# A convolution phase on Trainium2: bias as rows of the expansion, two chunks per accumulation, layernorm sums on ACT, shared PSUM banks

## The chip, the core and the metric

The kernel runs on one core of one Trainium2 chip. The metric is device time in microseconds (us) of one execution, all phases together. The engines are PE (TensorE), DVE (VectorE), ACT (ScalarE), POOL (GpSimd) and SP (SyncE, which here only issues DMAs). ACT issues DMAs too, on a queue of its own.

## The reference

The whole program is a convolution block, an attention block and an expert block. The change touches only the first part:

```python
def _path(x, w1, b1, ..., w3, b3, g3, be3, m3, v3):      # 32 paths, C = 64, D = 4
    h = relu(bn(einsum('nhwc,cd->nhwd', x, w1) + b1))
    h = relu(bn(conv3x3(h, w2) + b2))
    return relu(bn(einsum('nhwd,dc->nhwc', h, w3) + b3))
t1 = relu(paths.sum(axis=0) + x)                          # x is (8, 56, 56, 64)
z = layernorm(t1)                                         # no gain or offset of its own
q, k, v = z @ W_qkv.T                                     # input of the attention
```

The batch norms are folded into scales and biases. With the folded weights the expansion is relu(w3 h + b3) for 32 x 64 = 2048 channels, summed over the 32 paths.

## The kernel before, in words

`conv_phase` works through 8 images of 7 tiles, 56 tiles of 448 pixels (`PIX`). All engines run a program written out by hand, in step through semaphores. Names with an index t + k belong to a tile k ahead; a tile goes through the stages over several turns of the loop.

For each tile, PE computes the 1x1 reduction of tile t+3 (L435), then the expansion of tile t (`expand`, L458): 16 chunks of 128 channels, each one matmul of 72 rows x 448 pixels into one of two PSUM banks `psE`. The 72 rows are the 8 values of a pair of paths in nine products of bf16 parts, since h2 and w3 are each split in three. Between the chunks PE does the nine taps of the 3x3 convolution of tile t+2 (L445, at chunks 4 to 12), the fold of tile t-1 (`to_tokens`, L475: four products that add the two halves of the 128 rows of `acc` and turn them into token order), the transposes of z (L485) and the projections (L492, L496) of tile t-2, and the transposes of a sort that shares DVE (L237).

DVE takes each chunk out of PSUM. Chunk 0 is L761, chunks 1 to 15 are L765, each `max(psE, -b3) + acc`, and the sum of all biases is added at chunk 0 (L761). PE may be at most two chunks ahead. Between the chunks DVE does one half step of the sort at chunks 4 to 12 (L190 to L205), and the layernorm of tile t-1 (L687 to L720). It also makes the parts of h2 of tile t+1: `rest` (L740) ahead of chunk 0 and `last_part` (L745) ahead of chunk 3.

ACT does the relu of the convolutions (L542, L548), the parts (L550, L554), t1 (L571), the square root (L576), the moves of z and of q, k, v out of PSUM (L580 to L595), and two groups of DMAs: `store_parts` (L558) writes the parts of tile t+1 to DRAM once DVE's `last_part` is through, and `stack_parts` (L565) reads them back with nine DMAs of 8 x 16 rows into the stack of 72 rows that the expansion of tile t+1 multiplies. In ACT's order t1's relu and the move of z stand between the two.

SP stores q, k, v and t1 and loads the x of the next image, in this order, waiting for each.

These two lines tie a tile to the next: PE begins the expansion when all nine DMAs have landed, and ACT reads back when the store has landed.

```python
pe.wait_ge(stacked[t], 16 * 9 * (n + 1))                 # expand, ahead of chunk 0
act.wait_ge(parts_out[t], 16 * (n + 1))                  # stack_parts, ahead of its nine DMAs
```

Of the kernel before, what the change touches and what calls it, by code (L numbers as in the profile page):

```python
# [7 lines left out]
F32 = mybir.dt.float32  # L9
# [7 lines left out]
PATHS, DP = 32, 4  # L17
# [223 lines left out]
def conv_phase(nc, io, t1_dram, q_dram, kpad_dram, vpad_dram, sorted_dram):  # L241
# [3 lines left out]
    with ExitStack() as ctx:  # L245
# [23 lines left out]
        bn3 = sb("c_bn3", [128, 5, CHUNKS])  # L269
# [3 lines left out]
        s3 = sb("c_s3", [128, CHUNKS])  # L273
        b3 = sb("c_b3", [128, CHUNKS])
        sumb3 = sb("c_sumb3", [128, 1])
# [14 lines left out]
        acc = sb("acc", [128, 3, PIX])  # L290
        usum = sb("usum", [TOK, SUB, C])
        t1 = sb("t1", [TOK, TILES, SUB, C])
        cen = sb("cen", [TOK, SUB, C])
        sq = sb("sq", [TOK, SUB, C])
        z = sb("z", [TOK, TILES, SUB, C])
        stat = sb("stat", [TOK, TILES, 6, SUB])
# [35 lines left out]
        ln_step = sem("ln_step"); var_done = sem("var_done"); std_done = sem("std_done"); z_done = sem("z_done")  # L332
# [13 lines left out]
        parts_out = [sem(f"parts_out{t}") for t in range(TILES)]; w3_out = sem("w3_out")  # L346

        parts_dram = nc.dram_tensor("scratch_parts", [3, 128, 3, PIX], BF16, kind="Internal").ap()
        w3_dram = nc.dram_tensor("scratch_w3", [128, 3, 2 * C], BF16, kind="Internal").ap()
        w3_in = sem("w3_in"); part_done = [sem(f"part_done{k}") for k in range(2)]; rest_done = sem("rest_done"); split_done = sem("split_done")  # L350
# [3 lines left out]
        with nc.Block() as block:  # L354
            @block.sync
            def _(sp):
                loads = [(ident[:], io["ident"]), (pathmask[:], io["pathmask"]), (fold[:], io["fold"]),
                         (w1[:], io["w1"]), (w2c[:], io["w2"]), (w3c[:], io["w3"]),
                         (bn1[:], io["bn1"]), (bn2[:], io["bn2"]), (bn3[:], io["bn3"]), (bn3e[:], io["bn3e"]),
# [58 lines left out]
            @block.gpsimd  # L418
            def _(pool):
                pool.memset(zero[:], 0.0).then_inc(zero_set, 1)  # L420
                pool.memset(h1[:], 0.0).then_inc(zero_set, 1)

            @block.tensor
            def _(pe):
# [4 lines left out]
                pe.wait_ge(w3_in, 16 * 9)  # L429
# [22 lines left out]

                def expand(n, t, taps, others):
                    g = n * TILES + t
                    pe.wait_ge(stacked[t], 16 * 9 * (n + 1))
                    for c in range(CHUNKS):
                        wait(pe, stt_done, g * CHUNKS + c - 1)
                        pe.matmul(psE[c % 2][:, 0:PIX], w3[:, c, :], stack[SLOT[t]][:, c, :],  # L458
# [5 lines left out]
                        if c in others:  # L464
                            others[c]()
# [1557 lines left out]
```

## Time and profile before

| | us |
|---|---|
| runs of the kernel: median of 3 (lowest to highest) | 6679.88 (6672.78 to 6698.05) |
| profiled execution, its own time | 6678.68 |
| span of its profile, first to last instruction | 6677.0 |
| busy over the span: PE, DVE, ACT, POOL | 3300.1, 3314.2, 1279.8, 3235.9 |
| mean granted TensorE clock, share of full | 0.626 |
| DVE's first expansion instruction of the first and of the last tile, start | 146.9, 1486.6 |

The shares of busy time mix seven phases. The convolution is the first, and under a quarter of the span; the change leaves the rest of the program as it was. So the views are read for the stretch up to about 1520 us alone. Rows of a timeline give the start, the length, the engine and the line, and in brackets how long the engine was idle ahead of it and what ended that.

### The profile page before, as it was taken

Reading aid. Unit: us, or ns where it says so; the run is one execution under the profiler, and the core shown is the slowest. Engines: PE = TensorE matmul, PEld = TensorE weight load, DVE = VectorE, ACT = ScalarE, POOL = GpSimd, SP = SyncE. Lnnn points to the kernel's source line nnn. Section 1 sums busy time; section 2 is a strip of 40 time slices with the busy share of each in tenths; the row PEclk is TensorE's granted clock in tenths of the full one; section 3 lists DMA queues with packets and bytes.
Section 4 is the critical chain, followed back from the end, with each engine's and each line's share of the span. In section 5 each row is a group of like instructions: output and inputs, shape, how many; then the busy total and the mean of one; then the engine's idle time right before and its main releaser. Section 6 shows DMA issues by size and latency. Waiting matters only on the chain. (4 is left out here: it accounts for less than half of the span.)

```text
span 6677.0 us, 61674 instructions
## 1 busy us (share of the span) xinstructions
PE 3300.1 (49%) x16144; PEld 2324.1 (35%) x16144; DVE 3314.2 (50%) x4660; ACT 1279.8 (19%) x4613; POOL 3235.9 (48%) x2863
## 2 busy tenths in 40 slices
PE   2788778867888888845444300752222222222000
PEld 0344443436777777734333200431111111111000
DVE  4989889855776666634999200321111111111129
ACT  0122212214555555521000000110000000000000
POOL 0000000003444444414888777677777777777546
PEclk9877888866787777755555555555555555555555
DMA  6455555542222222233000100221111111111125
GB/s 137 79 84 86 86 83 86 86 74 66 65 67 63 65 66 62 60 95 83 8 8 8 20 8 2 79 60 32 32 32 32 32 32 32 31 31 28 25 71 203
DMA packets 557933, 384.50 MB, mean 58 GB/s; under 512 B 377084, under 2 KB 511004, under 8 KB 554884
## 3 DMA queue, kind: packets, MB, share of 16 engines
q1 hardware_dynamic: 357884, 237.32, 13.3%
q10 hardware_dynamic: 115304, 116.29, 9.3%
q0 software_dynamic: 84640, 29.72, 4.7%
q8 instruction: 37, 0.61, 0.0%
q14 instruction: 68, 0.56, 0.0%
HBM read 235.05 MB, written 147.68 MB: 57 GB/s over the span
## 5 line engine op out<-in xcount | busy, mean ns | idle before, releaser
L1457 POOL DMA_INDIRECT e_row<-scratch_table,e_edge x2048 | 2234.4, 1091 | 704.7 <-issue 670.9
L1635 PE MATMUL f_psY<-f_w,f_hid 128*128 128x64 f32 x1568 | 347.3, 423 | 1837.2 <-ACT f_hid L1586 1837.2
L1635 PEld LDWEIGHTS f_psY<-f_w,f_hid 128*128 128x128 f32 x1568 | 338.1, 332 | 1912.0 <-ACT f_hid L1586 1788.1
L907 POOL MEMSET a_wproj<- 128x128 f32 x1 | 0.2, 204 | 1523.5 <-POOLq L137 1523.5
L1537 DVE TENSOR_TENSOR e_e<-e_row,e_b 128x512 f32<-128x512 f32 x16 | 11.2, 698 | 1323.5 <-DMA e_row<-scratch_table,e_edge 1323.2
L914 POOL TENSOR_TENSOR q_exp<-q,a_spreadmask 64x1792 f32<-64x1792 f32 x112 | 362.7, 3238 | 620.1 <-DMA q<-scratch_q 603.9
L765 DVE SCALAR_TENSOR_TENSOR acc<-psE,c_b,acc 128x448 f32<-128x448 f32 x840 | 569.5, 678 | 105.5 <-PE psE L458 88.6
L1495 DVE TENSOR_TENSOR i_hot<-i_iota,i_digit 128x1024 bf16<-128x1024 f32 x512 | 581.4, 1209 | 9.3 <-DMA i_before<-in_before 9.3
L1024 ACT ACTIVATE prob<-psS,low 128x100 f32<-128x100 f32 x1568 | 513.0, 364 | 347.2 <-DVE low L1068 346.8
L962 PE MATMUL psS<-keys,q_exp 84*128 84x100 f32 x3136 | 507.3, 335 | 145.8 <-POOL q_exp L914 145.6
L962 PEld LDWEIGHTS psS<-keys,q_exp 84*128 84x128 f32 x3136 | 485.0, 247 | 165.3 <-issue 159.2
L458 PE MATMUL psE<-stack,c_w 72*128 72x448 bf16 x896 | 386.3, 449 | 312.7 <-DVE acc L765 183.6
L445 PE MATMUL psH<-h,c_w 128*128 128x448 f32 x1008 | 531.3, 615 | 0.9 <-ACT h L548 0.9
L1618 PE MATMUL f_psH<-i_hot 128*128 128x128 bf16 x2048 | 264.8, 311 | 326.6 <-DVE i_hot L1495 326.6
L1594 ACT ACTIVATE e_weight<-e_drop 128x1024 f32<-128x1024 f32 x16 | 16.9, 1056 | 1850.7 <-DVE e_drop L1550 1850.7
L1024 ACT ACTIVATION_READ_ACCUMULATOR prob<-psS,low 128x1 f32 x1568 | 356.1, 227 | 0.0
L1630 PE MATMUL f_psH<-f_z,f_w 64*128 64x512 f32 x392 | 352.4, 1077 | 2.3 <-DVE i_posi L1513 2.3
L986 PE MATMUL psO<-prob_t,val 100*64 100x128 f32 x3136 | 346.1, 346 | 0.9 <-issue 0.9
L458 PEld LDWEIGHTS psE<-stack,c_w 72*128 72x128 bf16 x896 | 96.2, 112 | 684.9 <-DVE acc L765 479.2
L1618 PEld LDWEIGHTS f_psH<-i_hot 128*128 128x128 bf16 x2048 | 197.3, 141 | 394.0 <-DVE i_hot L1495 394.0
L986 PEld LDWEIGHTS psO<-prob_t,val 100*64 100x64 f32 x3136 | 314.6, 178 | 22.0 <-issue 14.7
L1068 DVE TENSOR_REDUCE low<-psS 128x5 f32<-128x500 f32 x336 | 215.1, 643 | 209.6 <-PE psS L962 208.7
(271 smaller groups left out, 5262.4 us busy)
## 6 DMA issues: line engine op xcount, KB each, us to landing
stack<-scratch_parts ACTq DMA_DIRECT2D x504, 112.0 KB
val<-scratch_vpad SPq DMA_DIRECT2D x1120, 35.0 KB
e_row<-scratch_table,e_edge POOLq DMA_INDIRECT x2048
scratch_y<-f_y ACTq DMA_DIRECT2D x49, 512.0 KB
g_y<-scratch_y SPq DMA_DIRECT2D x28, 896.0 KB, 4.9
scratch_state<-e_state SPq DMA_DIRECT2D x16, 1536.0 KB, 6.0
scratch_parts<-h2p ACTq DMA_DIRECT2D x56, 336.0 KB, 2.2
keys<-scratch_kpad SPq DMA_DIRECT2D x112, 155.0 KB
```

What stands on the lines that cost most here:

```text
L445: m = pe.matmul(psH2[:, 0:PIX].rearrange("p (y x) -> p y x", x=W), w2[:, tap, :], h1[:, ROWS * t + dy:ROWS * (t + 1) + dy, dx:dx + W], sta ...
L458: pe.matmul(psE[c % 2][:, 0:PIX], w3[:, c, :], stack[SLOT[t]][:, c, :], start=True, stop=True).then_inc(e_ready, 1)
L765: dve.scalar_tensor_tensor(acc[:, SLOT[t]], psE[c % 2][:, 0:PIX], b3[:, c:c + 1], acc[:, SLOT[t]], ALU.max, ALU.add).then_inc(stt_done, 1)
L914: pool.tensor_tensor(q_exp[par][0:C], q[par][:].rearrange("c (b m) -> c b m", m=QB).unsqueeze(2).to_broadcast([C, BLOCKS, HEADS, QB]), spr ...
L962: m = pe.matmul(psS[bank][:, (blk - a) * KEYS:(blk - a + 1) * KEYS], q_exp[par][:, blk].rearrange("k h m -> k (h m)"), keys[par][:].rearra ...
L986: m = pe.matmul(psO[part][half * C:(half + 1) * C, (blk - a) * 128:(blk - a + 1) * 128], val[par][:, half * HALF + blk, :], prob_t[:, half ...
L1024: m = act.activation(prob[par][:, blk * KEYS:(blk + 1) * KEYS], psS[bank][:, (blk - a) * KEYS:(blk - a + 1) * KEYS], ACT.Exp, bias=low[par ...
L1457: pool.indirect_dma_start(out=row[s][:, f, :], out_offset=None, in_=table_dram, in_offset=bass.IndirectOffsetOnAxis(ap=edge[s][:, 0, f:f + ...
L1495: m = dve.tensor_tensor(hot[g % 2][d][:], iota[:].unsqueeze(1).to_broadcast([128, HOT, 128]), digit[par][:, d, g * HOT:(g + 1) * HOT].unsq ...
L1618: m = pe.matmul(psC, hot[g % 2][1][:, c, :], hot[g % 2][0][:, c, :], start=False, stop=False)
L1630: pe.matmul(psH[e][:], w1[:, e, :], z[par][:], start=True, stop=True).then_inc(hid_ready, 1)
L1635: m = pe.matmul(psY[par][:, j, e * C:(e + 1) * C], hid[e][:, j * 128:(j + 1) * 128], w2[:, e, :], start=True, stop=True)
```

## The change

- The bias b3 becomes three more rows of `w3` (its bf16 parts) against three rows of ones in each stack, so an expansion matmul has 75 rows. POOL sets the ones once; the bias rows go through DRAM once.
- `psE` becomes two pairs of banks. PE writes two chunks (a "duo") into a pair, and DVE takes both with one instruction of 896 elements: L788 for duo 0 (`max(psE, 0)`) and L791 for duos 1 to 7. `acc` holds both chunks of a duo apart, so the fold has eight products in place of four (L493), each pair accumulated in PSUM.
- Layernorm: ACT's relu of t1 is four instructions of 64 elements that also give the sums (L595), ACT squares with sums (L603, `squares`) and scales to z (L613, `normalise`), four instructions each. DVE keeps the residual sum and three operations on 112x4 elements, and gets a fourth small one (L746).
- The transposes of z share the bank of q and k, those of the sort the bank of the fold and v, with waits for each other's readers.
- Orders: `last_part` comes ahead of duo 1, sort steps belong to duos 2 to 6, the transposes of z to chunk 3. On ACT `normalise` of tile t-2 stands ahead of the second part, `squares` behind the stack's DMAs, `h2_relu` ahead of q, k, v.

```diff
-STACK = 9 * 2 * DP
-REST_AT, LAST_PART_AT = 0, 3
-SORT_SLOTS = (4, 5, 6, 7, 8, 9, 10, 11, 12)
+PARTS = 9 * 2 * DP
+STACK = PARTS + 3
+DUOS = CHUNKS // 2
+REST_AT, LAST_PART_AT = 0, 1
+LN_AT = (1, 3, 5, 7)
+SORT_SLOTS = (5, 6, 7, 8, 9, 10, 11, 12, 13)
...
-FOLD_AT, TURN_AT, PROJECT_AT = 0, 2, 13
+FOLD_AT, TURN_AT, PROJECT_AT = 0, 3, 13
...
-        psT = ps("psT", [128, 512])
-        psE = [ps(f"psE{i}", [128, 512]) for i in range(2)]
-        psTurn = ps("psTurn", [128, 512])
+        psE = [ctx.enter_context(nc.psum_tensor(f"psE{i}", [128, 2, 512], F32)) for i in range(2)]
+        psT = psQK
+        psTurn = psFV
...
@@ expand (PE)
-                        wait(pe, stt_done, g * CHUNKS + c - 1)
-                        pe.matmul(psE[c % 2][:, 0:PIX], w3[:, c, :], stack[SLOT[t]][:, c, :],
-                                  start=True, stop=True).then_inc(e_ready, 1)
+                        duo, half = divmod(c, 2)
+                        if half == 0:
+                            wait(pe, stt_done, g * DUOS + duo - 1)
+                        m = pe.matmul(psE[duo % 2][:, half, 0:PIX], w3[:, c, :], stack[SLOT[t]][:, c, :], start=True, stop=True)
+                        if half == 1:
+                            m.then_inc(e_ready, 1)
@@ to_tokens (PE)
-                        m = pe.matmul(psF[0:TOK, s * C:(s + 1) * C], acc[:, SLOT[t], s * TOK:(s + 1) * TOK], fold[:],
-                                      start=True, stop=True)
+                        for half in range(2):
+                            m = pe.matmul(psF[0:TOK, s * C:(s + 1) * C], acc[:, SLOT[t], half, s * TOK:(s + 1) * TOK], fold[:],
+                                          start=(half == 0), stop=(half == 1))
@@ relu (ACT)
-                    act.activation(t1[:, t], usum[:], ACT.Relu).then_inc(t1_done, 1)
+                    for s in range(SUB):
+                        m = act.activation(t1[:, t, s], usum[:, s], ACT.Relu, accum_out=stat[:, t, 0, s:s + 1])
+                    m.then_inc(t1_done, 1)
@@ squares, normalise (ACT, new)
+                        m = act.activation(sq[:, s], t1[:, t, s], ACT.Square, bias=stat[:, t, 1, s:s + 1], accum_out=stat[:, t, 2, s:s + 1])
...
+                        m = act.activation(z[:, t, s], t1[:, t, s], ACT.Identity, bias=stat[:, t, 6, s:s + 1], scale=stat[:, t, 5, s:s + 1])
@@ tile (DVE)
-                            dve.scalar_tensor_tensor(acc[:, SLOT[t]], psE[c % 2][:, 0:PIX], b3[:, c:c + 1], acc[:, SLOT[t]],
-                                                     ALU.max, ALU.add).then_inc(stt_done, 1)
+                            dve.wait_ge(stt_done, g * DUOS + duo)
+                            dve.scalar_tensor_tensor(acc[:, SLOT[t]], e, 0.0, acc[:, SLOT[t]], ALU.max, ALU.add).then_inc(stt_done, 1)
-                        if c % 2 == 0 and c >= 2 or c >= 14:
-                            if pending:
-                                pending.pop(0)()
+                        if duo in LN_AT and pending:
+                            pending.pop(0)()
```

The order on PE at the start of a tile, before: chunk 0, the fold of the tile before, chunks 1 and 2, the transposes of z.

```order
L435 MATMUL psH<-x_ch,c_w 128x448 [waits h1_done,x_loaded2]
L458 MATMUL psE<-stack,c_w 128x448 [waits stt_done,stacked6]
L475 MATMUL psFV<-c_fold,acc 112x64 [waits v_done,u_done,stt_done]
L475 MATMUL psFV<-c_fold,acc 112x64 x3
L458 MATMUL psE<-stack,c_w 128x448 [waits stt_done] x2
L485 MATMUL psT<-c_ident,z 64x112 [waits z_done,zt_done]
L485 MATMUL psT<-c_ident,z 64x112 x3
```

The same place now:

```order
L443 MATMUL psH<-x_ch,c_w 128x448 [waits h1_done,x_loaded2]
L470 MATMUL psE<-stack,c_w 128x448 [waits stt_done,stacked6]
L493 MATMUL psFV<-c_fold,acc 112x64 [waits v_done,u_done,stt_done]
L493 MATMUL psFV<-c_fold,acc 112x64 x7
L470 MATMUL psE<-stack,c_w 128x448
L470 MATMUL psE<-stack,c_w 128x448 [waits stt_done]
L470 MATMUL psE<-stack,c_w 128x448
L504 MATMUL psQK<-c_ident,z 64x112 [waits z_done,qk_done]
```

The fold still stands behind chunk 0, has twice the products, and chunk 1, without which DVE cannot begin the duo, stands behind it.

DVE at the turn from one tile to the next, before:

```order
L765 SCALAR_TENSOR_TENSOR acc<-psE,c_b,acc 128x448 [waits stt_done,e_ready]
L716 RECIPROCAL stat<-stat 112x4 [waits std_done]
L720 TENSOR_TENSOR z<-cen,stat 112x256 [waits ln_step]
L740 TENSOR_TENSOR h2r<-h,h2p 128x448 [waits split_done,part_done0]
L761 TENSOR_SCALAR acc<-psE,c_b,c_sumb 128x448 [waits e_ready]
L765 SCALAR_TENSOR_TENSOR acc<-psE,c_b,acc 128x448 [waits stt_done,e_ready] x2
L687 TENSOR_TENSOR usum<-psFV,x_tok 112x256 [waits f_ready]
L745 TENSOR_TENSOR h2p<-h2r,h2p 128x448 [waits part_done1]
```

And now:

```order
L791 SCALAR_TENSOR_TENSOR acc<-psE,acc 128x896 [waits stt_done,e_ready] x2
L744 RECIPROCAL stat<-stat 112x4 [waits std_done]
L746 TENSOR_TENSOR stat<-stat 112x4 [waits ln_step]
L766 TENSOR_TENSOR h2r<-h,h2p 128x448 [waits split_done,part_done0]
L788 TENSOR_SCALAR acc<-psE 128x896 [waits e_ready]
L771 TENSOR_TENSOR h2p<-h2r,h2p 128x448 [waits part_done1]
L791 SCALAR_TENSOR_TENSOR acc<-psE,acc 128x896 [waits stt_done,e_ready]
L731 TENSOR_TENSOR usum<-psFV,x_tok 112x256 [waits f_ready]
```

`last_part` (L745, now L771) now has one expansion instruction ahead of it in the tile, and the residual sum (`usum`) one more behind it.

ACT from the store of the parts to the reading of the stack and on, now (before, the two rows at L595 were one of 112x256, and those at L603 were not there):

```order
L581 DMA scratch_parts<-h2p 128x1344 [waits split_done]
L595 ACTIVATE t,stat<-usum 112x64 [waits u_done,t1_stored1]
L595 ACTIVATE t,stat<-usum 112x64 x3
L618 ACTIVATE z_ch<-psQK 64x448 [waits zt_ready]
L588 DMA stack<-scratch_parts 8x16x448 [waits parts_out3]
L588 DMA stack<-scratch_parts 8x16x448 x8
L603 ACTIVATE sq,stat<-t,stat 112x64 [waits squared,meaned]
L603 ACTIVATE sq,stat<-t,stat 112x64 x3
```

Everything that ACT does ahead of L588 puts off the reading of the stack.

## Rows read from the trace of the kernel before

**Rows 1.** The page's first line.
```profile
span 6677.0 us, 61674 instructions
```

**Rows 2.** DVE's first expansion instruction of each tile, all 56, by its line.
```profile
L761 DVE TENSOR_SCALAR acc<-psE,c_b,c_sumb x56: 736/743/745, 146.9 to 1486.6; 128x448 f32<-128x448 f32 x56
```

**Rows 3.** Windows: the 48 tiles with sort steps, then seven without.
```profile
core 0: us, PE busy (x) PEld busy (x) DVE busy (x) ACT busy (x) POOL busy (x), PEclk, DMA share, GB/s
146.93:1319.88 1172.95, 930.27 (x2974) 462.32 (x2974) 1052.00 (x1660) 232.18 (x516) 0.00 (x0) 0.81 0.51 84
1319.88:1486.58 166.70, 118.04 (x384) 62.09 (x384) 98.20 (x189) 30.89 (x71) 0.00 (x0) 0.69 0.50 83
```

**Rows 4.** Groups of lines on DVE, 200 to 1190 us: busy us, mean ns.
```profile
L197 DVE TENSOR_TENSOR sort_key<-sort_other 128x1024 f32<-128x1024 f32 x64 | 77.8, 1216 | 0.0
...
L740 DVE TENSOR_TENSOR h2r<-h,h2p 128x448 f32<-128x448 f32 x40 | 24.7, 618 | 0.0
```

**Rows 5.** Timeline inside a tile with a sort step at each chunk.
```profile
1018.39 0.68 DVE L765 SCALAR_TENSOR_TENSOR acc<-psE,c_b,acc 128x448 f32<-128x448 f32 x1
1018.98 0.41 DVE L700 TENSOR_TENSOR cen<-t,stat 112x256 f32<-112x256 f32 x1
...
1019.32 1.22 DVE L197 TENSOR_TENSOR sort_key<-sort_other 128x1024 f32<-128x1024 f32 x1
...
1020.45 0.68 DVE L765 SCALAR_TENSOR_TENSOR acc<-psE,c_b,acc 128x448 f32<-128x448 f32 x1
```

**Rows 6.** Timeline of the same tile, from the end of the one before.
```profile
1002.67 0.68 DVE L765 SCALAR_TENSOR_TENSOR acc<-psE,c_b,acc 128x448 f32<-128x448 f32 x1 [0.87 <-PE psE L458]
...
1004.72 0.56 PE L458 MATMUL psE<-stack,c_w 72*128 72x448 bf16 x1
...
1005.07 1.62 PE L475 MATMUL psFV<-c_fold,acc 128*112 128x64 f32 x8
...
1005.32 0.74 DVE L761 TENSOR_SCALAR acc<-psE,c_b,c_sumb 128x448 f32<-128x448 f32 x1
...
1007.11 1.47 DVE L765 SCALAR_TENSOR_TENSOR acc<-psE,c_b,acc 128x448 f32<-128x448 f32 x2 [1.04 <-PE psE L458]
...
1009.47 0.34 ACTq L558 DMA_DIRECT2D scratch_parts<-h2p  x1
...
1011.69 3.34 ACTq L565 DMA_DIRECT2D stack<-scratch_parts  x9
...
1027.80 0.51 SPq L392 DMA_DIRECT2D scratch_q<-qk  x1
```

**Rows 7.** Windows of the same tile: clock, DMA share, GB/s end each row.
```profile
1004.72:1011.69 6.97, 6.78 (x23) 3.84 (x22) 5.72 (x10) 2.03 (x4) 0.00 (x0) 0.59 0.47 121
...
1023.00:1025.50 2.50, 1.55 (x5) 0.64 (x6) 2.50 (x4) 0.00 (x0) 0.00 (x0) 1.00 0.51 69
1025.50:1027.80 2.30, 2.00 (x12) 1.20 (x11) 2.19 (x5) 1.47 (x4) 0.00 (x0) 0.94 0.01 1
```

**Rows 8.** Timeline of a tile without sort steps.
```profile
1390.83 0.56 PE L458 MATMUL psE<-stack,c_w 72*128 72x448 bf16 x1 [7.78 <-DMA stack<-scratch_parts]
...
1397.81 3.32 ACTq L565 DMA_DIRECT2D stack<-scratch_parts  x9
...
1408.37 0.50 SPq L392 DMA_DIRECT2D scratch_q<-qk  x1
```

**Rows 9.** Timeline: first read of a stack, then the expansion that waited; three tiles.
```profile
425.55 1.78 ACTq L565 DMA_DIRECT2D stack<-scratch_parts  x5
...
443.95 0.55 PE L458 MATMUL psE<-stack,c_w 72*128 72x448 bf16 x1 [5.27 <-DMA stack<-scratch_parts]
...
571.23 1.78 ACTq L565 DMA_DIRECT2D stack<-scratch_parts  x5
...
586.03 0.55 PE L458 MATMUL psE<-stack,c_w 72*128 72x448 bf16 x1 [1.35 <-DMA stack<-scratch_parts]
...
1412.91 0.55 PE L458 MATMUL psE<-stack,c_w 72*128 72x448 bf16 x1 [3.81 <-DMA stack<-scratch_parts]
```

**Rows 10.** Timeline of ACT in the attention phase: instructions with a sum.
```profile
1700.87 0.34 ACT L1024 ACTIVATE prob<-psS,low 128x100 f32<-128x100 f32 x1 [4.71 <-DVE low L1068]
1701.11 0.19 ACT L1024 ACTIVATION_READ_ACCUMULATOR prob<-psS,low 128x1 f32 x1
1701.20 0.34 ACT L1024 ACTIVATE prob<-psS,low 128x100 f32<-128x100 f32 x1
```

**Rows 11.** Timeline of ACT in a tile: t1's relu, z's move.
```profile
1010.00 0.42 ACT L571 ACTIVATE t<-usum 112x256 f32<-112x256 f32 x1 [3.98 <-DVE h2p L745]
...
1010.33 0.52 ACT L580 ACTIVATE z_ch<-psT 64x448 f32<-64x448 f32 x1
```

More of the change, by code:

```diff
@@ L2 @@
+from collections import Counter
 from contextlib import ExitStack
@@ L421, in _ @@
                 pool.memset(h1[:], 0.0).then_inc(zero_set, 1)
+                pool.wait_ge(zero_set, 2)
+                for k, a in enumerate(stack):
+                    wait(pool, ones_set, k)
+                    pool.memset(a[64:STACK], 1.0).then_inc(ones_set, 1)
             @block.tensor
@@ L451, in conv3 @@
                     return [lambda tap=tap: one(tap) for tap in range(9)]
+                issued = Counter()
                 def expand(n, t, taps, others):
@@ L462, in expand @@
                         if (g, c) in turn_at:
+                            wait(pe, u_done, issued["folds"])
+                            wait(pe, v_done, issued["values"])
                             sort.turn(pe, psTurn, ident, *turn_at.pop((g, c)))
+                            issued["rounds"] += 1
                         if c in others:
@@ L481, in z_to_channels @@
                     pe.wait_ge(z_done, g + 1)
-                    wait(pe, zt_done, g)
+                    wait(pe, qk_done, g)
                     pe.sem_inc(passed, 1)
@@ L490, in project @@
                     pe.wait_ge(zt_done, g + 1)
-                    wait(pe, qk_done, g)
                     pe.matmul(psQK[:, 0:PIX], wqkv[:, 0:128], z_ch[:, t], start=True, stop=True).then_inc(qkv_ready, 1)
                     wait(pe, v_done, g)
-                    pe.wait_ge(u_done, min(g + 2, N * TILES))
+                    pe.wait_ge(u_done, issued["folds"])
+                    wait(pe, turn_done, issued["rounds"])
                     for s in range(SUB):
@@ L498, in project @@
                     m.then_inc(qkv_ready, 1)
+                    issued["values"] += 1
                 def image(n, first, last):
@@ L600, in image @@
                             h1_relu(*ahead(n, t, 3))
+                        if not (first and t <= 1):
+                            normalise(*ahead(n, t, -2))
                         if not (last and t + 1 >= TILES):
@@ L609, in image @@
                             stack_parts(*ahead(n, t, 1))
+                        if not (first and t == 0):
+                            squares(*ahead(n, t, -1))
+                        if not (last and t + 2 >= TILES):
+                            h2_relu(*ahead(n, t, 2))
                         if not (first and t <= 1):
                             qkv(*ahead(n, t, -2), first)
-                        if not (last and t + 2 >= TILES):
-                            h2_relu(*ahead(n, t, 2))
                         if not (first and t == 0):
-                            layernorm(*ahead(n, t, -1))
+                            deviation(*ahead(n, t, -1))
                 for t in range(3):
@@ L628, in _ @@
                 image(N - 1, False, True)
+                normalise(N - 1, TILES - 2)
                 turned(N - 1, TILES - 2)
                 relu(N - 1, TILES - 1, False)
+                squares(N - 1, TILES - 1)
                 qkv(N - 1, TILES - 2, False)
-                layernorm(N - 1, TILES - 1)
+                deviation(N - 1, TILES - 1)
+                normalise(N - 1, TILES - 1)
                 turned(N - 1, TILES - 1)
@@ L716, in inverse @@
                         dve.reciprocal(st(5), st(4)).then_inc(ln_step, 1)
-                    def scale():
-                        dve.wait_ge(ln_step, at(6))
-                        dve.tensor_tensor(z[:, t], cen[:], bc(5), ALU.mult).then_inc(z_done, 1)
-                    return [residual, total, minus_mean, center, square, squares, variance, inverse, scale]
+                        dve.wait_ge(ln_step, base + g + 1)
+                        dve.tensor_tensor(st(6), st(1), st(5), ALU.mult).then_inc(scaled, 1)
+                    return [residual, minus_mean, variance, inverse]
                 dve.wait_ge(edges_in, 48)
@@ L1958, in host_layout @@
         "bn1": bn("1"), "bn2": bn("2"),
-        "bn3": f(np.stack([conv(k + "3").reshape(CHUNKS, 128).T for k in ("B", "G", "Be", "M", "V")], axis=1)),
+        "bn3t": f(np.stack([conv(k + "3").reshape(CHUNKS, 128) for k in ("B", "G", "Be", "M", "V")], axis=1)),
         "bn3e": f(np.stack([np.repeat(conv(k + "3"), DP, axis=0) for k in ("G", "V")], axis=1)),
```

102 lines of the change are left out of this document (51 added, 51 removed).

## The prediction

> **What bounds the kernel now.** I read the windows first, because the shares of the whole page mix seven phases. The change is confined to the convolution, whose 56 tiles start between 146.9 and 1486.6 us [rows 2] of a span of 6677.0 [rows 1]. The 48 tiles that carry sort steps take 1172.95 us, 24.44 each, with DVE busy 90% of the time; the seven behind them take 166.70 us, 23.81 each, with DVE busy only 59% [rows 3]. Dropping the sort freed DVE and gave almost nothing back. So a second thing close under DVE sets a tile's length, and the timeline names it: without sort steps PE stands 7.78 us idle until the stack's DMAs land [rows 8].
>
> That second thing is a loop from tile to tile, and I call it the **stack loop**. It has three terms. From the start of chunk 0 on PE to DVE's first expansion instruction: 1004.72 to 1005.32, 0.60 us. From there to the first read of the next stack, 1005.32 to 1011.69, 6.37 us [rows 6]. From that read until the next chunk 0 can start, T. For the seven tiles without sort, T = 23.81 - 0.60 - 6.37 = 16.84 us. The single tiles scatter: 1397.81 to 1412.91 is 15.1, 571.23 to 586.03 is 14.8, 425.55 to 443.95 is 18.4 [rows 8, 9].
>
> T is longer than the load itself. In the tile of rows 6 the DMA share falls to 0.01 from 1025.5 on [rows 7], so its load took 13.8 us at most; there SP's stores start only at 1027.80 [rows 6]. Where PE waits, they start under the load: 1408.37 is 10.6 us behind its first read [rows 8]. The early start of SP's traffic (q, k, v, x, t1) costs the load some 3 us.
>
> In the tile of rows 6 DVE is the bound: starts of instructions follow each other by 0.59 us behind an expansion (18.39 to 18.98), 0.34 behind a layernorm operation, 1.13 behind a sort half step [rows 5].
>
> **The change on DVE, priced.** From 448 to 1024 elements a DVE instruction grows by 1216 - 618 ns [rows 4], 1.04 ns an element. So an expansion over a duo occupies 0.59 + 0.47 = 1.06 us. Before: 16 x 0.59 = 9.4 us a tile; now 8 x 1.06 = 8.5. Five layernorm operations leave (total, center, square, squares, scale), 5 x 0.34 = 1.7 us, and a small one comes. With fewer waits between neighbours that is some 3 us less work for DVE. But DVE cannot start a tile until chunk 1, which stands behind the fold. Chunk 1 reached DVE 2.39 us behind chunk 0 (1004.72 to 1007.11), of which the fold of eight instructions is 1.62 [rows 6]. I take the doubled fold at 2 x 1.62, because the clock in that stretch is 0.59 on average, that is mostly the 1.2 GHz level [rows 7], and stays there after a wait for the stack. Then DVE's first instruction starts 2.39 + 1.62 = 4.01 us behind chunk 0, not 0.60.
>
> If DVE alone set the tile, its length would be: from the first expansion to the last duo's start 7 x 1.06 + 9 x 1.13 of sort + about 0.5 last part + 0.35 residual + 0.3 small ones = 18.7; the last duo 1.14; then the fold 3.24, chunk 1 and the hop 0.7. Together 23.8 us, against 25.2 for such a tile now. The moved bias costs nothing in the matmul: 448 columns pass whether the rows are 72 or 75.
>
> **The change in the stack loop.** First term: 4.01 (was 0.60). Second term: first expansion 1.06, last part 0.53 to the next start, duo 1 1.06, residual 0.42 and a hop, together 3.1 until ACT may begin t1's relu. That is now four instructions with a sum. ACT starts such pairs 0.33 us apart at 100 elements (1700.87 to 1701.20) [rows 10]; for 64 elements I take 0.30, so 1.2 us plus the last one's end. Then z's move, 0.52 [rows 11], and a hop: 5.05 us from the first expansion to the first read of the stack. The store no longer decides: issued at 1.8, it lands as before 2.2 us later (1009.47 to 1011.69) [rows 6], at 4.0. So the second term falls by 1.3 us, because the last part moved up. Third term: DVE reaches duo 4's end about 12 us into the tile, PE projects then, ACT moves h2, q and k, and SP's first store starts at about 15.5, 10.5 us behind the first read. That is the pattern of rows 8 in every tile, so T = 16.84 everywhere.
>
> Loop: 4.01 + 5.05 + 16.84 = **25.9 us**. It exceeds DVE's 23.8, so it sets the tile. The loop's two first terms are worse by 9.06 - 6.97 = 2.1 us. What DVE gains is hidden under the load.
>
> The four relus are where a page speaks against the change. By the rows above they cost 1.2 us. The Trainium skill (VectorE: DVE Perf Modes, the errata-adjusted cycle table) gives ScalarE 224 cycles plus one an element at 1.2 GHz for a source in SBUF, paid by every instruction, and advises large tiles. By it, and with the reading of the sum added in full, the four would take about 1.9 us, and the sum would come out 38 us higher. The rows decide, since they show the pairs overlapping.
>
> **The other edits.** `squares` waits for duo 3 (about 8.7 us in), stands behind the nine DMA issues (until 8.5) and is done about 10.2; what queues behind it, h2's relu, waits for the ninth tap until about 13 anyway. DVE needs the squares at duo 5 (15.4). `normalise` (four times about 0.2 us) stands ahead of the second part; both end well before the stack lands in a loop-bound tile. Shared banks: a sort transpose waits for the residual and v, a projection for the sort's copies; these are done in the tile before or two duos earlier. If not, some tiles lose up to 1 us, and DVE has 2 us in hand. These I cost at nothing under the stack loop; if the cover goes, they count for DVE. At the start of the phase one more DMA stands behind the others: 0 to 5 us, I take 1. At the end the longer fold and the four-fold instructions run bare: 2 us.
>
> **The sum.** 48 x (25.90 - 24.44) = 70; 7 x (25.90 - 23.81) = 15; edges 3. That is +88 us on the profiled execution's 6678.68, so 6766. That execution lies 1.2 us under the median of the runs, 6679.88; I leave the difference. About 0.5% (33 us) is what a measurement of this kernel can tell from no change, so 6647 to 6713 counts as the same.
>
> **The rivals.**
> 1. *The load stays short.* T is 14.8 us (the short one of rows 9) instead of 16.84. Then loop (23.86) and DVE (23.8) are level: 48 x -0.6, plus 3 at the edges, about 6654; up to T = 15.8 the time stays under 6713. For it: T scatters by 3.6 us from tile to tile with a cause that I do not know. Against: the mean of seven tiles. Chance 0.20.
> 2. *DVE's release counts: faster.* PE keeps the full clock through the fold, whose added half then costs 0.8 us, and SP's stores do not slow the load (13.8). The loop is 3.2 + 5.05 + 13.8 = 22.0, DVE's tile 23.0: 48 x -1.4, 7 x -0.8, about 6608. It decides below T = 14.7. For it: DVE is at 90% in 48 tiles. Against: the share of DMA in rows 8's pattern, and that the added half of the fold starts right behind a wait. Chance 0.14.
> 3. *The duo saves nothing.* Across two banks an instruction takes 2 x 0.68 us and the DVE tile becomes about 25.4. Still under the loop, so the time is the forecast's; the page then shows DVE's work unchanged. It counts as part of the forecast.
> 4. *The load gets longer still*, T = 18.4 as in rows 9, because now x's loads collide too: loop 27.5, 48 x 3.0 + 7 x 3.7 + 3 = +173, 6852. Chance 0.08.
>
> **How the numbers follow.** The forecast, stack loop with T between 15.8 and 18: 0.58; with rival 4 slower has 0.66. Same 0.20, faster 0.14. Likeliest is 6766. The range leaves out the lower half of rival 2 and the upper end of rival 4: 6640 to 6835. It takes in the other relu price (+38) and fold prices from 0.8 to 1.62 (-45).
>
> **What would show it.** In the changed trace: PE's chunk 0 preceded by idle time ended by the stack's DMA in nearly all 56 tiles, also those with sort; fold near 3.2 us and DVE's first expansion about 4 us behind chunk 0; expansions of 896 elements at about 1.14 us; the first read about 5 us behind the first expansion; SP's q store about 10 us behind that; DVE busy near 80% of a tile; tiles about 25.9 us. Wrong if few tiles wait for the stack, if T is under 14.7, or if the tiles shorten while DVE stays above 85%.

## The result, and the profile after

| | before | after |
|---|---|---|
| median of the runs (lowest to highest), us | 6688.97 (6672.78 to 6701.66), 4 runs | 6785.81 (6773.34 to 6802.61), 4 runs |
| profiled execution / its span | 6678.68 / 6677.0 | 6779.98 / 6778.2 |
| a tile with sort steps (48) / without (7) | 24.44 / 23.81 | 25.97 / 25.85 |

The ratio is 1.0148, interval 1.0113 to 1.0183: slower by 1.5%, or 97 us. The forecast was 6766, slower.

The page's first line and its busy times, after (before: [rows 1]):

```profile
span 6778.2 us, 62626 instructions
...
PE 3312.8 (49%) x16592; PEld 2419.6 (36%) x16592; DVE 3133.2 (46%) x3990; ACT 1481.8 (22%) x5677; POOL 3276.7 (48%) x2866
```

DVE has 181 us less to do than before and the kernel is 101 us longer. The windows of the 48 tiles with sort steps and of the seven without (after; columns as in [rows 3]):

```profile
145.36:1391.98 1246.62, 940.75 (x3365) 549.04 (x3364) 896.96 (x1089) 401.24 (x1409) 0.00 (x0) 0.75 0.50 79
1391.98:1572.92 180.94, 122.47 (x439) 71.40 (x438) 72.47 (x104) 55.45 (x204) 0.00 (x0) 0.71 0.49 74
```

Over both stretches the tiles grew from 1339.65 to 1427.56 us, +88: 1.60 us in each of 55. They start 1.6 us sooner (145.36 for 146.93), and the other 15 us of the 101 lie behind the last tile's start. Runs of one kernel differ by up to 29 us, so I read nothing into those 15. DVE is now busy for 72% of a tile with sort steps, where it was 90%, and the tiles with and without sort have the same length. Something else sets both. The list of waits names it: first after (200 to 1390 us: total, times, longest), then before (200 to 1300 us).

```profile
DVE acc L788 <- PE psE L470: 279.9, 45, 11.1
PEld psE L470 <- DMA stack<-scratch_parts: 273.1, 46, 9.0
PE psE L470 <- DMA stack<-scratch_parts: 236.5, 45, 8.2
```

```profile
PE psE L458 <- DMA stack<-scratch_parts: 52.5, 28, 5.3
DVE acc L761 <- PE psE L458: 27.4, 20, 3.9
```

PE's wait for the stack rose from 52.5 us to 236.5, and DVE inherits it with the fold on top, 279.9 us ahead of its first expansion instruction. One of the longer tiles on the timeline, 27.05 us from one first expansion of DVE to the next:

```profile
1050.11 1.09 DVE L788 TENSOR_SCALAR acc<-psE 128x896 f32<-128x896 f32 x1 [4.70 <-PE psE L470]
1051.64 1.08 DVE L791 SCALAR_TENSOR_TENSOR acc<-psE,acc 128x896 f32<-128x896 f32 x1
...
1051.76 0.35 ACTq L581 DMA_DIRECT2D scratch_parts<-h2p  x1
...
1053.09 0.26 ACT L595 ACTIVATE t<-usum 112x64 f32<-112x64 f32 x1 [4.09 <-DVE usum L731]
...
1053.35 0.24 ACT L595 ACTIVATE t<-usum 112x64 f32<-112x64 f32 x1
...
1054.06 0.52 ACT L618 ACTIVATE z_ch<-psQK 64x448 f32<-64x448 f32 x1
...
1055.02 3.59 ACTq L588 DMA_DIRECT2D stack<-scratch_parts  x9
...
1065.86 0.51 SPq L396 DMA_DIRECT2D scratch_q<-qk  x1
...
1073.29 0.55 PE L470 MATMUL psE<-stack,c_w 75*128 75x448 bf16 x1 [6.67 <-DMA stack<-scratch_parts]
1073.63 3.11 PE L493 MATMUL psFV<-c_fold,acc 128*112 128x64 f32 x16
...
1077.16 1.09 DVE L788 TENSOR_SCALAR acc<-psE 128x896 f32<-128x896 f32 x1 [6.74 <-PE psE L470]
```

The loop's three terms stand there one behind another: chunk 0 at 1073.29 to DVE's first expansion at 1077.16, 3.87 us (0.60 in [rows 6]); first expansion to first read, 1050.11 to 1055.02, here 4.91; first read to chunk 0, 18.27. The means over all tiles, in us; in brackets, in how many PE stood idle for more than 0.15 us until the stack landed:

| | chunk 0 to DVE | DVE to first read | T | tile |
|---|---|---|---|---|
| before, with sort (31 of 48 wait) | 0.73 | 6.3 | 17.4 | 24.44 |
| before, without (all 7 wait) | 0.59 | 6.5 | 16.75 | 23.81 |
| forecast | 4.01 | 5.05 | 16.84 | 25.90 |
| after, with sort (47 of 48 wait) | 3.87 | 4.29 | 17.80 | 25.97 |
| after, without (all 7 wait) | 3.87 | 3.95 | 18.03 | 25.85 |

Where a tile doesn't wait, its T holds other waits too; over the 31 tiles of the kernel before that do, T is 17.2. Most of those waits are short: 12 of the 48 are over 1.5 us, after 47 are. So before the loop stood level with DVE, and now it stands clear above.

### The profile page after: what moved, and what is told of

Read it like the earlier page. It is cut to its first block and busy times, and to the rows that moved or that the text cites. A ratio compares the mean times of both kernels' runs of the same rounds, so it can differ in the third digit from the quotient of the medians.

```text
span 6778.2 us, 62626 instructions
## 1 busy us (share of the span) xinstructions
PE 3312.8 (49%) x16592; PEld 2419.6 (36%) x16592; DVE 3133.2 (46%) x3990; ACT 1481.8 (22%) x5677; POOL 3276.7 (48%) x2866
## 5 line engine op out<-in xcount | busy, mean ns | idle before, releaser
L470 PE MATMUL psE<-stack,c_w 75*128 75x448 bf16 x896 | 363.3, 445 | 372.9 <-DMA stack<-scratch_parts 321.3
L791 DVE SCALAR_TENSOR_TENSOR acc<-psE,acc 128x896 f32<-128x896 f32 x392 | 424.6, 1083 | 58.2 <-PE psE L470 51.5
L1610 ACT ACTIVATE f_hid<-f_psH,f_b 128x512 f32<-128x512 f32 x196 | 129.6, 688 | 944.2 <-PE f_psH L1654 903.8
```

The costliest lines, as they stand in the source:

```text
L470: m = pe.matmul(psE[duo % 2][:, half, 0:PIX], w3[:, c, :], stack[SLOT[t]][:, c, :], start=True, stop=True)
L791: dve.scalar_tensor_tensor(acc[:, SLOT[t]], e, 0.0, acc[:, SLOT[t]], ALU.max, ALU.add).then_inc(stt_done, 1)
```

## The experiments

The theory: the loop over the stack sets the tile, the doubled fold, with chunk 1 behind it, lengthened it by some 3.3 us, the earlier last part shortened it by 2, and SP's traffic accounts for 3 us of T. Rivals: DVE is the bound after all; or ACT's new work delays the read; or T is the load's own length.

### Does the fold set the tile, and is DVE free?

`e1_half_fold` folds only the first chunk of each duo and leaves the second out of the sum:

```diff
-                        for half in range(2):
-                            m = pe.matmul(psF[...], acc[:, SLOT[t], half, ...], fold[:], start=(half == 0), stop=(half == 1))
+                        m = pe.matmul(psF[...], acc[:, SLOT[t], 0, ...], fold[:], start=True, stop=True)
```

> The changed kernel with a fold of four products in place of eight: the sum over paths leaves out every second chunk. Stack loop: the first expansion instruction of a tile on DVE starts 2.3 us behind chunk 0 in place of 3.87, the load's length stays, so a tile takes 24.4 us in place of 25.96: 88 us less, about 6698. Rival (the queues of the DMA engines are full, and a tile takes what its traffic takes): the load gets longer by what the fold gives back, and the time stays at 6786.

`e2_dve_pad` keeps the fold and gives DVE one more instruction of 896 elements in every tile:

```diff
+                        if duo == 6:
+                            constant = ident[:].unsqueeze(1).to_broadcast([128, 7, 128])
+                            dve.tensor_tensor(spare[:], constant, constant, ALU.add)
```

> The changed kernel with one more DVE instruction of 896 elements (about 1.08 us) ahead of duo 6 in every tile. Stack loop: it fits in DVE's idle time, the tile stays within 0.2 us of 25.96 and the time within 12 us of 6786. Rival (DVE sets the tile): 1 us a tile, 56 us, 6842.

Measured: without the second half of the fold 6685.56 us, ratio to before 0.9982 (0.9958 to 1.0007); chunk 0 to DVE fell to 2.39 us and the tile with sort to 24.55. With the added instruction 6793.98, ratio 1.0155 (1.0120 to 1.0189), tile 26.04. The groups of DVE's lines of that kernel, 200 to 1190 us (busy, mean ns, idle ahead):

```profile
L792 DVE TENSOR_SCALAR acc<-psE 128x896 f32<-128x896 f32 x38 | 41.5, 1091 | 200.4 <-PE psE L471 200.4
L787 DVE TENSOR_TENSOR spare<-c_ident 128x896 f32<-128x896 f32 x38 | 41.0, 1078 | 0.0
```

41 us of work went in, and the idle time in front of the first expansion gave up 34 of them (234.4 us in the changed kernel over the same stretch, 200.4 here). The added half of the fold is worth as much as the whole gap to before. The loop of `e1_half_fold` is not that of before, though: its terms are 2.39, 4.16 and 18.0 us with sort, so a dearer first term and a longer T stand against the cheaper second one. DVE's work costs next to nothing. Both as the theory has it.

### Is T SP's doing?

`e3_sp_late`: SP's stores and loads of a tile wait until the stack of the next has landed, so no store of q, k, v or t1 and no load of x runs beside the stack's reads. `e4_before_sp_late` is the same edit in the kernel before.

```diff
+                    if not (last and t + 3 >= TILES):
+                        m, u = ahead(n, t, 3)
+                        sp.wait_ge(stacked[u], 16 * 9 * (m + 1))
+                        sp.sem_inc(passed, 1)
                     sp.wait_ge(qk_done, g + 1)
```

> The changed kernel, but SP waits with q, k, v (and so with x and t1 behind them) until the stack of the tile that loads then has landed. If SP's traffic lengthens the load: T falls from 17.85 to about 13.8 us, the loop to 21.9, and DVE and the fold become the bound at about 23.4 us a tile: 140 us less, about 6645, which is under the kernel before. Rival (the load is slow by itself, or because the shared rows of DRAM are): T stays near 17 and the time at 6786 or above, since the stores come later.

> The kernel before with the same wait on SP. If SP's traffic lengthens the load: the seven tiles without sort fall from 23.81 to about 21 us, the 13 sort tiles that wait for their stack lose 2 to 3 us each, the others stay: 45 to 55 us less, about 6640. Rival: no change, 6689.

Both missed: 6793.01 us, ratio 1.0162 (1.0126 to 1.0198), and 6720.57, ratio 1.0041 (1.0015 to 1.0067). T stayed: 17.7 with sort and 17.5 without in `e3_sp_late`, 17.5 and 17.4 in `e4_before_sp_late`. The packets bear out that the edit does what it should: in 54 of 55 loads of `e3_sp_late`, and in all 55 of `e4_before_sp_late`, none of SP's data moves beside the stack's. A tile of `e3_sp_late` on the timeline, and its windows (PEclk, DMA share and GB/s end each row):

```profile
1062.84 3.56 ACTq L592 DMA_DIRECT2D stack<-scratch_parts  x9
...
1078.66 0.56 PE L474 MATMUL psE<-stack,c_w 75*128 75x448 bf16 x1 [4.78 <-DMA stack<-scratch_parts]
...
1078.84 0.49 SPq L400 DMA_DIRECT2D scratch_q<-qk  x1
```

```profile
1064.84:1066.84 2.00, 1.37 (x6) 0.70 (x6) 2.00 (x4) 0.34 (x2) 0.00 (x0) 1.00 0.58 68
...
1074.84:1076.84 2.00, 0.00 (x0) 0.00 (x0) 1.90 (x3) 0.00 (x0) 0.00 (x0) 0.50 0.53 78
1076.84:1077.84 1.00, 0.00 (x0) 0.00 (x0) 0.71 (x3) 0.76 (x3) 0.00 (x0) 0.50 0.17 22
1077.84:1078.84 1.00, 0.18 (x1) 0.10 (x1) 0.00 (x0) 1.00 (x4) 0.00 (x0) 0.50 0.00 0
```

With nothing of SP's beside it the load still moves data for 14 us at a flat share of 0.53 to 0.58, as if its engines could take no more. The data ends in the window that ends at 1077.84, and chunk 0 starts about 0.9 us behind the last packet. Over the 54 waiting tiles of the changed kernel that gap is 0.8 to 2.0 us, 1.4 in the mean: it runs to the last update of the stack's semaphore, and chunk 0 follows 0.05 us behind that. So "the load took 13.8 us at most" was wrong twice: the end of the DMA share is not the landing (in that tile of before the stack landed 15.2 us behind its first read), and it was one of the shorter loads, 17.0 us to the landing in the mean. SP's traffic is not what the mean T is made of.

The two runs don't take SP's traffic away, they move it beside the store of the parts. There it costs something: in `e4_before_sp_late` a store lands 3.1 us behind its issue in the mean with sort, before 2.3, the second term grows to 7.2 us and the tile with sort to 25.33. So SP's traffic can slow this loop, but through the store. Why T scatters from 14.5 to 20 us from tile to tile stays open; the tile's place in the image says little about it (means of 17.1 to 19.0 by place).

### Can the fold and the relus be got out of the loop?

`e5_fold_late` moves the fold behind chunk 3, the residual and the sort steps later with it, and the reads ahead of t1's relu:

```diff
-LN_AT = (1, 3, 5, 7)
-SORT_SLOTS = (5, 6, 7, 8, 9, 10, 11, 12, 13)
-FOLD_AT, TURN_AT, PROJECT_AT = 0, 3, 13
+LN_AT = (2, 3, 5, 7)
+SORT_SLOTS = (6, 7, 8, 9, 10, 11, 12, 13, 14)
+FOLD_AT, TURN_AT, PROJECT_AT = 3, 4, 13
@@ ACT's order (of the edit only the new place is shown)
+                            stack_parts(*ahead(n, t, 1))      # was behind relu and turned
```

> The changed kernel with the fold behind chunk 3 (duos 0 and 1 come first), the residual sum behind duo 2, sort steps one slot later, and ACT's reading of the stack ahead of t1's relu. Stack loop: DVE starts 0.9 us behind chunk 0, the first read stays 3.9 behind that, the load stays at 17.8: a tile of 22.6 us, about 3.3 us less, 180 us in all, near 6605 and under the kernel before. Rival (DVE and ACT set the tile, the fold is only where the wait shows): the fold's time comes back later in the tile and the time stays above 6740.

Measured 6674.15, ratio 0.9965 (0.9941 to 0.9989): the fold's cost is gone, the rest of the expected gain is not. The first term fell to 1.3 us. The second rose (4.68 us with sort): the last part now waits for the second part on ACT, which stands behind `normalise`, so the store starts 1.65 to 3.1 us into the tile, where it was 1.65 in every tile. The reads ahead of t1's relu could gain nothing, since in the changed kernel too they start 0.02 us behind the store's landing. And T came out at 18.3 with sort and 18.5 without, for 17.8 and 18.0.

`f1_ln_alone` is the other half: the kernel before with the layernorm's new split alone (relu with sums, squares and scaling on ACT, in ACT's new order; five small instructions left on DVE), one chunk at a time, fold undoubled, the transposes of z at chunk 3.

```diff
-                    act.activation(t1[:, t], usum[:], ACT.Relu).then_inc(t1_done, 1)
+                    for s in range(SUB):
+                        m = act.activation(t1[:, t, s], usum[:, s], ACT.Relu, accum_out=stat[:, t, 0, s:s + 1])
...
-                    return [residual, total, minus_mean, center, square, squares, variance, inverse, scale]
+                    return [residual, minus_mean, variance, inverse]
...
-                        if c % 2 == 0 and c >= 2 or c >= 14:
+                        if c in (2, 6, 11, 15):
```

> The kernel before with the layernorm part of the change alone: sums, squares and scaling on ACT, in ACT's new order. It takes 1.7 us a tile from DVE. If the loop already held the tiles of the kernel before (0.6 + 6.4 + 17.3 = 24.3 against 24.4 measured), nothing is gained: 6680 to 6700. Rival (DVE at 90% busy was the bound): 1 us a tile of the 48 with sort, 6640. Second rival (the instructions on ACT put off the reading of the stack): 40 us more, 6730.

Measured 6678.98, ratio 0.9974 (0.9949 to 1.0000). DVE's five dropped operations buy nothing to speak of, because the kernel before already stood at its own loop: 0.6 + 6.5 + 17.2 = 24.3 us in the tiles with sort of this run, against 24.44 in the kernel before. 27 of the 48 tiles with sort now wait for the stack for more than 1.5 us; 12 did before.

### Is T the way the load is spread?

The share of 0.57 points at engines, not bytes. Each of the nine DMAs has 8 partitions. `e7_wide` reads the same bytes, in the same rows of 896 B, with three DMAs of 24 partitions (w3's rows are laid out to match, and PE waits for three landings; both left out here):

```diff
-                        for i in range(3):
-                            at = (3 * j + i) * HC
-                            act.dma_start(stack[SLOT[t]][at:at + HC], by_chunk(parts_dram[SLOT[t], :, i])).then_inc(stacked[t], 16)
+                        act.dma_start(stack[SLOT[t]][3 * HC * j:3 * HC * (j + 1)],
+                                      parts_dram[SLOT[t]].rearrange("(c k) i x -> (k i) c x", c=CHUNKS)).then_inc(stacked[t], 16)
```

> The changed kernel with the stack's rows in another order, so that three DMAs of 24 partitions read it in place of nine of 8; bytes and result are the same. If the load's own length is what the loop waits for (it moves on few of the 16 DMA engines; its share is 0.57): 24 rows spread over more engines, T falls from 17.8 to about 12.5, the loop to 20.6, and the fold with DVE becomes the bound at 23.3 to 23.8 us a tile: 130 us less, near 6650. Rival (DRAM or the common traffic sets the load's pace): T stays above 16 and the time above 6750.

Measured 6512.98 us (6493.19 to 6527.97), ratio 0.9747 (0.9700 to 0.9793), 137 us under what was expected. The load of one tile in windows, first of the changed kernel (first read at 1055.02), then of `e7_wide` (first read at 1036.23); GB/s last:

```profile
1056.22:1058.22 2.00, 2.00 (x8) 0.86 (x5) 2.00 (x3) 0.00 (x0) 0.00 (x0) 1.00 0.56 83
1058.22:1060.22 2.00, 2.00 (x7) 0.88 (x6) 2.00 (x4) 1.44 (x8) 0.00 (x0) 1.00 0.60 63
...
1064.22:1066.22 2.00, 1.73 (x11) 0.90 (x10) 2.00 (x4) 1.80 (x6) 0.00 (x0) 1.00 0.58 65
```

```profile
1038.23:1040.23 2.00, 2.00 (x8) 1.06 (x7) 2.00 (x4) 0.68 (x4) 0.00 (x0) 1.00 0.86 179
1040.23:1042.23 2.00, 1.70 (x5) 0.51 (x4) 2.00 (x3) 0.76 (x6) 0.00 (x0) 1.00 0.84 147
1042.23:1044.23 2.00, 1.39 (x5) 0.65 (x6) 2.00 (x3) 0.24 (x1) 0.00 (x0) 1.00 0.71 125
1044.23:1046.23 2.00, 1.73 (x11) 1.19 (x12) 2.00 (x4) 1.93 (x4) 0.00 (x0) 1.00 0.01 2
```

The data is through 8 us behind the first read, ahead of SP's stores, and the stack lands 9.0 us behind it in the mean, where it was 17.8; the share is 0.85 for 0.57. Only two or three tiles without sort still wait for the stack, and the tiles without sort fell to 16.85 us. The Trainium skill (DMA: Bandwidth & Descriptors, "Why a DMA increments its semaphore by 16 and not by 1") says that a DMA is dealt to the largest number of engines up to 16 that divides the slowest dimension of both its sides: 8 for 8 rows, 12 for 24. The traces agree in the shares, which stand as 0.57 to 0.85, close to 8 to 12. They also agree in the packets. A load moves 1152 packets of 896 B in either kernel, and besides them small ones of 4 B: 72 in the changed kernel, 8 for each of nine DMAs, and 36 in `e7_wide`, 12 for each of three.

Spread or number of DMAs? `e11_wide_nine` keeps the 24 partitions and cuts the chunks into three ranges, nine DMAs again:

```diff
+                        for lo, hi in ((0, 6), (6, 11), (11, CHUNKS)):
+                            act.dma_start(stack[SLOT[t]][3 * HC * j:3 * HC * (j + 1), lo:hi],
+                                          parts_dram[SLOT[t]].rearrange("(c k) i x -> (k i) c x", c=CHUNKS)[:, lo:hi]).then_inc(stacked[t], 16)
```

> The wide reading again (24 partitions in each DMA, same bytes, same rows of 896 B), but cut by chunks into nine DMAs in place of three, so that it differs from the changed kernel's reading in the partitions of a DMA alone and from the three wide ones in the number of DMAs alone. If what shortens the load is the spread of each DMA over partitions and DMA engines, hardly a tile waits for the stack, the tiles with sort take 22.3 to 22.8 us (the issues on ACT's queue are 3.4 us again instead of 1.3) and the time is 6500 to 6550 us. Rival: it is the number of DMAs (a fixed cost of each, nine of them one behind another). Then first read to chunk 0 is about 17.8 us again, the tiles take 26 us and the time is about 6785.

Measured 6505.81 us (6484.08 to 6521.85), ratio 0.9756 (0.9721 to 0.9790). Its DVE instruction that opens each tile, by its line, and one tile's windows:

```profile
L788 DVE TENSOR_SCALAR acc<-psE x56: 1090/1091/1093, 138.2 to 1324.3; 128x896 f32<-128x896 f32 x56
```

```profile
1039.66:1041.66 2.00, 1.65 (x5) 0.48 (x3) 2.00 (x3) 1.30 (x8) 0.00 (x0) 1.00 0.85 146
1041.66:1043.66 2.00, 1.37 (x5) 0.63 (x6) 2.00 (x3) 0.22 (x1) 0.00 (x0) 1.00 0.66 113
1043.66:1045.66 2.00, 1.73 (x11) 1.20 (x12) 2.00 (x4) 1.93 (x4) 0.00 (x0) 1.00 0.00 0
```

1186.1 us over 55 tiles is 21.57 each, `e7_wide` has 21.59. The queue's line on the pages of the changed kernel, of `e7_wide` and of this run (packets, MB, packet time as a share of 16 engines' span):

```profile
q10 hardware_dynamic: 115387, 116.32, 9.5%
q10 hardware_dynamic: 113371, 116.31, 7.3%
q10 hardware_dynamic: 117403, 116.33, 7.0%
```

2016 packets fewer and 2016 more are 36 in each of 56 loads: 72, 36 and 108 of the small ones, 12 a DMA wherever it has 24 partitions. It is the spread; nine DMAs or three is the same. Partitions and engines of a DMA changed together, so these runs don't tell them apart.

### With the load short: what is the change worth, and what bounds then?

`e9_before_wide` gives the kernel before the three wide reads (the diff of `e7_wide`).

> The kernel before with the three wide reads of the stack in place of nine. Its loop falls to about 0.6 + 6.4 + 12 = 19, so DVE is its bound: tiles with nine sort steps stay at 25.2 us, those with fewer shrink, the mean of the 48 goes from 24.4 to about 23.3, the seven without sort to about 20: some 75 us less, near 6615. Then the change itself, measured between this kernel and the changed one with the same reads (6513), is worth 100 us to the good. Rival (the saving on DVE is no more real with the load out of the way): this kernel lands at 6513 as well.

Measured 6581.37, ratio 0.9811 (0.9789 to 0.9832), 22.83 us a tile. Against `e7_wide` the change under study now gains. How much depends on the measure: the tiles of the two profiled executions give 55 x 1.24 = 68 us, the ratios, each to the kernel before in its own round of runs, 0.9747 / 0.9811 = 0.9935, some 43 us, with intervals that just touch. The same edit that loses 97 us above a long load gains 40 to 70 above a short one; 100 was expected.

`f3_wide_pad` is `e7_wide` with the added DVE instruction of `e2_dve_pad`.

> The changed kernel with wide reads and the added DVE instruction of 1.08 us a tile. With nine narrow reads it cost 0.05 us a tile. If DVE and the fold are the bound now: 1.1 us in each of 48 tiles, near 6568. Rival (the load still ends the tiles): no change, 6513.

Measured 6572.15, ratio 0.9776 (0.9740 to 0.9813). That is 59 us on `e7_wide` by the medians, of which the kernel before shows 16 between the two rounds of runs too; the intervals of the ratios overlap. The trace is clearer: a tile with sort takes 23.07 for 22.28. The added 1.08 us costs 0.8 in each of these tiles, where it cost 0.07 above. DVE and what it waits for are the bound now.

What it waits for is the fold: in `e7_wide`, 200 to 1190 us,

```profile
DVE acc L787 <- PE psE L470: 116.9, 45, 3.6
```

Two tries to hide it. `e8_wide_late` is `e5_fold_late` with the wide reads. `e10_wide_mid` has the fold at chunk 5, in the sort's stretch, the residual sum behind the first sort step of duo 3, sort steps one slot later and the reads ahead of t1's relu (the last three are left out here):

```diff
-LN_AT = (1, 3, 5, 7)
...
-FOLD_AT, TURN_AT, PROJECT_AT = 0, 3, 13
+LN_AT = (4, 6, 7)
...
+FOLD_AT, TURN_AT, PROJECT_AT = 5, 3, 13
```

> Both edits of the two runs ahead. Neither the load (12.5) nor the fold stands ahead of DVE: loop 0.9 + 3.9 + 12.5 = 17.3, so DVE's own work of some 21 us in a tile with nine sort steps is the bound, and PE's in the others: about 21 us a tile, near 6520. Rival (some other wait at the turn of the tile, or the shared banks, holds it): above 6600.

> The changed kernel with wide reads, the fold behind chunk 5, where DVE has an expansion and a sort step to do meanwhile, the residual sum behind the first sort step of duo 3, and ACT's reads ahead of t1's relu. DVE no longer waits 2.6 us for chunk 1: tiles of about 20.5 us in place of 22.3, near 6440. Rival (PE in program order is as full as DVE, and the fold's time only moves, as it did behind chunk 3, where the time was 6533): 6500 or more.

Measured 6532.81, ratio 0.9765 (0.9722 to 0.9808), tile with sort 22.94; and 6564.46, ratio 0.9789 (0.9767 to 0.9811), tile with sort 22.83. Neither gains on `e7_wide` (22.28). The first came out within 13 us of what was expected, the second missed by 124. The waits of `e10_wide_mid` on DVE, 200 to 1190 us:

```profile
DVE acc L792 <- PE psE L470: 71.8, 60, 2.4
DVE usum L730 <- PE psFV L493: 56.8, 40, 2.8
DVE h2p L770 <- ACT h2p L577: 19.8, 43, 0.6
```

With its short waits for the sort's transposes DVE waits 170 us there, and 151 in `e7_wide`. In `e8_wide_late` it waits 175, and most of it stands in front of the later duos (L790, 132 us) in place of duo 0. So the fold's three microseconds on PE did not vanish where I moved them. That it is the two pairs of banks that let DVE run out of duos is my reading; no run had a third pair. The best kernels of the study are `e7_wide` and `e11_wide_nine`, 2.5% under before and some 4% under the changed kernel (0.9747 / 1.0148 = 0.9605).

## Why the prediction was right, and where it was not

- **What bounds: right.** The stack loop was said to bind in every tile; 47 of 48 with sort and all seven others wait for the stack. DVE's share fell to 72%; near 80% was said.
- **First term, 4.01: right**, 3.87 measured. The fold is 3.11 us for 2 x 1.62, at the lower clock as argued (PEclk 0.50, the 1.2 GHz level, in the windows of a tile whose PE waited). `e1_half_fold` shows that the added half of the fold is worth the difference to before.
- **Second term, 5.05: wrong by 0.8, 4.29 and 3.95 measured.** The step "The store no longer decides" failed: it decides in every tile. In 37 of 55 the first read starts 3.88 to 3.93 us in, that is 2.2 us behind the store at 1.65, the time from store to read that [rows 6] show. The timeline of such a tile, after:

```profile
223.36 1.09 DVE L788 TENSOR_SCALAR acc<-psE 128x896 f32<-128x896 f32 x1 [7.28 <-PE psE L470]
...
225.02 0.35 ACTq L581 DMA_DIRECT2D scratch_parts<-h2p  x1
...
226.35 0.26 ACT L595 ACTIVATE t<-usum 112x64 f32<-112x64 f32 x1 [8.88 <-DVE usum L731]
...
227.25 0.27 ACTq L588 DMA_DIRECT2D stack<-scratch_parts  x1
...
227.32 0.52 ACT L618 ACTIVATE z_ch<-psQK 64x448 f32<-64x448 f32 x1
```

The four relus take 0.97 us (226.35 to 227.32; 1.2 said), and the first read is issued 0.07 us before z's move even starts: they end in time, and the move is not in the path at all. The price of the relus does not enter the sum. In the tile of 1050.11 store, relus and move stand at the same places (1.65, 2.98 and 3.95 us in), and yet the read starts at 4.91: the trace has that store landing at 1054.99, 3.23 us behind its issue, and the read 0.02 us behind the landing. The same 0.02 stands in each of the 39 tiles for which the trace gives the store's landing, and in the kernel before as well. So ACT's work between store and read delayed nothing in either kernel, though the text ahead of the prediction says that all of it puts off the reading. The second term is 1.65 us to the store and its landing, 2.6 in the mean with sort, from 2.2 to 4.0. Why a third of the stores land late stays open. With a store that lands at 4.0, as the prediction itself had it, the sum would have been 1.05 us a tile, 58 us, lower. On the relus' price: the Trainium skill (VectorE: DVE Perf Modes, the errata-adjusted cycle table) has 224 cycles plus one an element for an instruction of ScalarE, 0.24 us at 64 elements and 1.2 GHz, and the trace agrees with 0.24 to 0.26. What failed in the estimate of 1.9 us (+38 on the sum) was its own addition of the sum's reading in full: the pairs start 0.24 to 0.26 us apart, so the reading of 0.19 us lies under the next instruction. Even in full, with the 0.19 of [rows 10], it would have been 1.7 us.
- **Third term, 16.84: wrong by 1.0 and 1.2, 17.80 and 18.03 measured, and its reason fell.** Part of the miss is the choice of tiles: the sort tiles of before that waited for the stack had 17.2 already, the seven without sort 16.75. Why it rose by 0.6 us more is not shown. "The early start of SP's traffic costs the load some 3 us" was an inference from one tile whose share fell to 0.01 at 1025.5 [rows 7]; `e3_sp_late` and `e4_before_sp_late` removed the traffic and T did not move, and `e7_wide` and `e11_wide_nine` show what T consists of: 8 partitions a DMA. Rival 4 had a T of 18.4, nearer to the measured one than the forecast's, but its reason, x's loads colliding, fell with the same run.
- The two errors have opposite signs and nearly cancel: 3.87 + 4.29 + 17.80 = 25.96, where 25.90 was said. That the sum of 6766 comes so near is luck in these two terms, right though the mechanism and the first term are.
- **DVE's gain is hidden: right.** Expansions over a duo take 1.08 to 1.09 us (1.14 said); rival 3, that the duo saves nothing, is out. `e2_dve_pad` shows that DVE's work is not in the sum after, `f1_ln_alone` that 1.7 us less of it was worth at most 0.5% before.
- **Edges, 3 us:** the first tile starts 1.6 us sooner, so the new DMA there shows no cost. What stands behind the last tile, 15 us, is within the scatter of the runs.
- **Rivals 1 and 2** needed T of 15.8 or less, and 14.7. Single tiles reach 14.5, the mean never does with 8 partitions a DMA. Rival 2's sum also prices the seven tiles without sort by DVE's tile of 23.0; by its own loop of 22.05 they would save 1.8 us each, not 0.8, and it would come out 7 us lower.

## What to carry to other kernels

Work taken from a busy engine is worth nothing while a loop through a load ends level with it; follow the loop from the buffer's release to the next landing, and price what the change adds to that loop before what it saves. When the DMA share is flat and well under one while an engine waits for the load, look at how many partitions each DMA has before blaming other traffic. Once the load is short, price the same change anew: here it turned from 97 us lost to 40 to 70 won. And where a read waits for a store, look up when the store landed before pricing the instructions that stand between the two.

## What the runs showed of the hardware that was not expected

- 1.03 MB in rows of 896 B landed 17.8 us behind the first read in DMAs of 8 partitions, at 60 to 80 GB/s, and 9.0 us behind it in DMAs of 24 partitions, at 125 to 179 GB/s. The share rose 1.5 times and the rate about twice. The packets themselves got shorter: one of 896 B took 117 ns in the mean in the changed kernel, 76 in `e7_wide` and 70 in `e11_wide_nine`. Why stays open.
- Between the last data of a load and the start of the matmul that waits lie 0.8 to 2.0 us, 1.4 in the mean, in the changed kernel; about 0.9 in the tile of `e3_sp_late` shown above.
- The same store of 344 kB landed 2.2 to 4.0 us behind its issue in the changed kernel, and 2.2 to 5.3 with SP's traffic moved beside it (`e4_before_sp_late`).
- ACT's queue issues DMAs while instructions ahead of them in its order still compute: the first read at 227.25 stands ahead of z's move at 227.32, which comes before it in ACT's program.
- An instruction of DVE over two PSUM banks, 896 elements, takes 1.08 us where two of 448 took 2 x 0.68. By the 0.47 us that 448 more elements cost ([rows 4]) it would be 1.15, so the second bank shows no cost of its own.
